# Ternary weights of a feed-forward layer made in pieces during the attention ahead of it, and its layer norm in two groups

### What is the reference?

```python
x = x + _L0_xattn_ref(_layernorm(x), ctx_1024, ctx_1024)   # 16 heads of 16, rotary, causal
x = x + _L0_ffn_ref(_layernorm(x), fast_b, w_fc, w_proj, u, v, gate)
x = x + _L1_xattn_ref(_layernorm(x), ctx_1024, ctx_1024, ...)
x = x + _L1_ffn_ref(_layernorm(x), ...)

def _bitlinear(x, w_latent):
    scale = clip(mean(abs(w_latent), axis=1, keepdims=True), 1e-05, None)
    tern = clip(round(w_latent / scale), -1.0, 1.0)
    return x @ (tern * scale).T

def _L0_ffn_ref(x, fast_b, w_fc, w_proj, u, v, gate):      # 256 -> 1024 -> 256, rank 16
    h = _bitlinear(x, w_fc) + gate * (x @ v.T @ fast_b.T @ u.T)
    r = maximum(h, 0.0)
    return _bitlinear(r * r, w_proj)
```

### What was edited?

The work of VectorE on the two ternary matrices is cut into twelve pieces (half sums, half scalings, half cuts), one at the end of each of the steps 16 to 27; the small parts go to steps 27 to 29, the last operation of the ternary weights to step 29, the split of the low-rank matrix to step 30. Fifteen of the sixteen groups of turns are done inside steps 30 and 31. Eight more steps are written out instead of looped. The layer norm is done for tiles 0 to 27 inside the steps, with GpSimd's power in place of ScalarE's square root, and for the last four tiles at the start of the next block. The largest row scale is found by two turns through TensorE instead of GpSimd's reduction. The diff, without renumbered turns and declarations:

```diff
--- before.py
+++ after.py
@@ -92,9 +92,9 @@
     eng.wait_ge(sem, value)
-def steps(eng, step, count, per, ahead, behind):
-
-    last = (count - ahead) // per
+def steps(eng, step, count, per, ahead, behind, tail=0):
+
+    last = (count - ahead) // per - tail
     for o in range(-ahead, per):
         step(Tile(0, o, per, count))
     with eng.Fori(1, last) as it:
...
@@ -141,6 +141,18 @@
     c.link(nc.vector.tensor_tensor(lnw[:, 3, :], ve, vo, ALU.add))
     c.link(nc.vector.scalar_tensor_tensor(lnw[:, 4, :], lnw[:, 3, :], 1.0 / D, lnw[:, 2, :], ALU.mult, ALU.add))
+
+def layer_norm_scales(nc, dve, m, sqrt_turn, lo=0, hi=TILES):
+
+    layer_norm_variances(nc, dve, m, sqrt_turn, lo, hi)
+    layer_norm_ends(nc, dve, m, sqrt_turn, lo, hi)
+
+
+def layer_norm_ends(nc, dve, m, sqrt_turn, lo=0, hi=TILES):
+
+    lnw, rstd, nmr = m.lnw[:, :, lo:hi], m.rstd[:, lo:hi], m.nmr[:, lo:hi]
+    c = Chain(dve, m.ln_steps)
+    c.n = LN_STEPS * (sqrt_turn - 1) + LN_VAR
     dve.wait_ge(m.ln_sqrt, sqrt_turn)
     c.link(nc.vector.reciprocal(rstd, lnw[:, 5, :]))
@@ -159,6 +171,14 @@
     act.wait_ge(m.ln_steps, LN_STEPS * (turn - 1) + LN_VAR)
     nc.scalar.activation(m.lnw[:, 5, lo:hi], m.lnw[:, 4, lo:hi], ACT.Sqrt, bias=m.eps_t[:]).then_inc(m.ln_sqrt, 1)
+
+
+def layer_norm_powers(nc, pool, m, turn, lo=0, hi=TILES):
+
+    pool.wait_ge(m.ln_steps, LN_STEPS * (turn - 1) + LN_VAR)
+    nc.gpsimd.tensor_scalar(m.lnw[:, 5, lo:hi], m.lnw[:, 4, lo:hi], LN_EPS, None, ALU.add).then_inc(m.ln_eps, 1)
+    pool.wait_ge(m.ln_eps, turn - 2)
+    nc.gpsimd.tensor_tensor(m.lnw[:, 5, lo:hi], m.lnw[:, 5, lo:hi], m.half[:, lo:hi], ALU.pow).then_inc(m.ln_sqrt, 1)
 def attention(nc, A, m):
@@ -250,7 +270,13 @@
             "(t n p) d -> t p n d", p=P, n=TH * QB)
         x_dram = A["x"].rearrange("b (t p) d -> b p t d", p=P)
         c_dram = A["ctx_1024"].rearrange("b (t p) d -> b p t d", p=P)
-        CONSTS = 14
+        CONSTS = 15
+        WRITTEN = 2
+        PIECES = {TILES - 16: ("sum", 0, 0), TILES - 15: ("sum", 0, 1), TILES - 14: ("sum", 1, 0), TILES - 13: ("sum", 1, 1),
+                  TILES - 12: ("scale", 0, 0), TILES - 11: ("scale", 0, 1), TILES - 10: ("cut", 0, 0), TILES - 9: ("cut", 0, 1),
+                  TILES - 8: ("scale", 1, 0), TILES - 7: ("scale", 1, 1), TILES - 6: ("cut", 1, 0), TILES - 5: ("cut", 1, 1)}
+        TURNS = {(TILES - 2, 2): (0, 3), (TILES - 2, 5): (3, 5), (TILES - 2, 7): (5, 7), (TILES - 2, 9): (7, 9),
+                 (TILES - 1, 1): (9, 11), (TILES - 1, 3): (11, 13), (TILES - 1, 7): (13, 15)}
         ATT_STEPS = 5
         PADS = 2
         ROT_STEPS = 4
@@ -322,7 +348,7 @@
                                      maxparts[:, near.slot2, w, :]).then_inc(maxrow_loaded[near.slot], 16)
             sp.wait_ge(consts, CONSTS)
-            steps(sp, step, TILES, RB, AHEAD, 1)
+            steps(sp, step, TILES, RB, AHEAD, 1, WRITTEN)
         @block.vector
         def _(dve):
@@ -417,24 +443,30 @@
                     for b in LOOK_STEPS[t.n]:
                         look(b)
+                if isinstance(t.it, int) and t.n in PIECES:
+                    wts.piece(weights, *PIECES[t.n])
+                if isinstance(t.it, int) and t.n == TILES - 5:
+                    wts.small_u(weights)
+                if isinstance(t.it, int) and t.n == TILES - 4:
+                    dve.wait_ge(rot_steps, ROT_STEPS * TILES)
+                    wts.small_v(weights)
                 if isinstance(t.it, int) and t.n == TILES - 3:
-                    wts.row_scales(weights, 0)
-                    wts.row_scales(weights, 1)
-                if isinstance(t.it, int) and t.n == TILES - 2:
-                    wts.small_parts(weights)
-                if isinstance(t.it, int) and t.n == TILES - 1:
-
                     dve.wait_ge(turned_ready, TILES)
                     dve.wait_ge(hi_ready, TILES)
                     dve.wait_ge(lo_ready, TILES)
-                    dve.wait_ge(rot_steps, ROT_STEPS * TILES)
-                    wts.ternary(weights, 0)
-                    wts.ternary(weights, 1)
+                    wts.whole(weights, 0)
+                    wts.small_rest(weights)
+                    dve.wait_ge(att_steps, ATT_STEPS * (TILES - TB))
+                    layer_norm_variances(nc, dve, m, 3, 0, TILES - TB)
+                    wts.whole(weights, 1)
+                if isinstance(t.it, int) and t.n == TILES - 2:
                     wts.low_parts(weights)
-
-            steps(dve, step, TILES, RB, AHEAD, 1)
+                    layer_norm_ends(nc, dve, m, 3, 0, TILES - TB)
+                if isinstance(t.it, int) and t.n == TILES:
+                    wts.largest_scale(weights, ps_misc)
+
+            steps(dve, step, TILES, RB, AHEAD, 1, WRITTEN)
             dve.wait_ge(att_steps, ATT_STEPS * TILES)
-            layer_norm_scales(nc, dve, m, 3)
             wts.hidden_bound(weights)
         @block.gpsimd
...
@@ -502,6 +535,8 @@
                     largest(1, B)
                 if POOL_OUT == 0 and t.plus(-1).inside():
                     add_out(t.plus(-1))
+                if isinstance(t.it, int) and t.n == TILES - 2:
+                    layer_norm_powers(nc, pool, m, 3, 0, TILES - TB)
                 if t.plus(5).inside():
                     rotate(t.plus(5))
                 if POOL_OUT == 1 and t.plus(-1).inside():
@@ -510,8 +545,7 @@
                     low_part(t.plus(4))
             pool.wait_ge(rope_loaded, 16)
-            steps(pool, step, TILES, RB, AHEAD, 1)
-            wts.largest_scale(pool)
+            steps(pool, step, TILES, RB, AHEAD, 1, WRITTEN)
         wts.list_turns()
@@ -583,13 +617,11 @@
                         load_v(t.plus(3))
                     if t.inside():
                         exps(t, e)
-                    if isinstance(t.it, int) and t.n == TILES - 1 and e == WEIGHTS_AT:
-                        wts.turns.scalar(act, 0, wts.LOW)
-
-            steps(act, step, TILES, RB, AHEAD, 1)
-            wts.turns.scalar(act, wts.LOW, wts.LOW + 4)
-            layer_norm_roots(nc, act, m, 3)
-            wts.turns.scalar(act, wts.LOW + 4)
+                    if isinstance(t.it, int) and (t.n, e) in TURNS:
+                        wts.turns.scalar(act, *TURNS[t.n, e])
+
+            steps(act, step, TILES, RB, AHEAD, 1, WRITTEN)
+            wts.turns.scalar(act, wts.GROUPS - 1)
         @block.tensor
         def _(pe):
@@ -656,11 +688,13 @@
                             weigh(t.plus(-1), k)
                     if t.inside():
                         exp_unit(t, e)
-                    if isinstance(t.it, int) and t.n == TILES - 1 and e == WEIGHTS_AT:
+                    if isinstance(t.it, int) and (t.n, e) in TURNS:
                         pe.wait_ge(max_done, NM * TILES)
-                        wts.turns.tensor(pe, 0, wts.LOW)
-            steps(pe, step, TILES, RB, AHEAD, 1)
-            wts.turns.tensor(pe, wts.LOW)
+                        wts.turns.tensor(pe, *TURNS[t.n, e])
+            steps(pe, step, TILES, RB, AHEAD, 1, WRITTEN)
+            pe.wait_ge(maxlo_ready, TILES)
+            wts.turn_largest(pe, ps_misc)
+            wts.turns.tensor(pe, wts.GROUPS - 1)
 def rope_tables():
...
@@ -760,27 +796,33 @@
             sp.dma_start(self.gw_raw[32 * k:32 * k + NH], A[f"L1_xattn_{name}gate_w"].rearrange("h (k d) -> h k d", d=D)).then_inc(loaded["gates"], 16)
             sp.dma_start(m.gate_bias[32 * k:32 * k + NH], A[f"L1_xattn_{name}gate_b"].unsqueeze(1)).then_inc(loaded["gates"], 16)
-    def row_scales(self, c, which):
+    def piece(self, c, what, which, half):
         nc, raw, size = self.nc, (self.fc_raw, self.pj_raw)[which], self.sizes[which]
-        c.eng.wait_ge(self.loaded[("fc", "pj")[which]], 16)
-        c.link(nc.vector.tensor_reduce(size[:, 0, :], raw[:], AX.X, ALU.add, apply_absolute_value=True))
-        c.link(nc.vector.tensor_scalar(size[:, 1, :], size[:, 0, :], 1.0 / raw.shape[2], 1e-5, ALU.mult, ALU.max))
-        self.ready["scales", which] = c.link(nc.vector.reciprocal(size[:, 2, :], size[:, 1, :]))
-
-    def ternary(self, c, which):
-
-        nc, raw, size, tern = self.nc, (self.fc_raw, self.pj_raw)[which], self.sizes[which], self.tern[which]
-        for b in range(raw.shape[1]):
-            c.mark(nc.vector.tensor_scalar(raw[:, b, :], raw[:, b, :], size[:, 2, b:b + 1], MAGIC, ALU.mult, ALU.add))
-        c.sync()
-        c.link(nc.vector.tensor_scalar(raw[:], raw[:], -MAGIC, 1.0, ALU.add, ALU.min))
-        self.ready["tern", which] = c.link(nc.vector.tensor_scalar(tern, raw[:], -1.0, None, ALU.max))
-
-    def small_parts(self, c):
-
-        nc, m, v_size, relu_size = self.nc, self.m, self.v_size, self.relu_size
-        fc_size, pj_size = self.sizes
+        n = raw.shape[1] // 2
+        here = raw[:, half * n:(half + 1) * n, :]
+        if what == "sum":
+            if half == 0:
+                c.eng.wait_ge(self.loaded[("fc", "pj")[which]], 16)
```

(79 more changed lines are left out.)

### Where does the old version spend its time?

One profiled execution on the slowest core, in us unless ns is written; L12 is line 12 of the kernel. 1 busy time (PEld: TensorE's weight loads), 2 busy tenths in 40 slices (PEclk: granted clock), 3 DMA queues, 4 the chain that ended last, 5 costly groups with the idle time before them and its releaser, 6 DMA issues. The chain is left out here.

```text
span 1054.7 us, 19823 instructions
## 1 busy us (share of the span) xinstructions
PE 851.3 (81%) x6178; PEld 507.4 (48%) x6178; DVE 803.7 (76%) x1467; ACT 629.8 (60%) x1216; POOL 440.9 (42%) x399
## 2 busy tenths in 40 slices
PE   0188999999999983788998698499999997268598
PEld 0144555555555532355555453376666675223255
DVE  4676888888888885477887755648888888859875
ACT  4146877877877764556664365765555557246590
POOL 4735666667667210354444310333333330089300
PEclk9998999999999986799999999598998998579889
DMA  9335434444434300000000020000000000000012
GB/s 317 91 78 144 102 87 95 97 88 95 98 87 97 72 1 1 1 1 1 1 0 1 4 88 7 1 1 2 2 1 0 0 1 1 0 1 1 0 60 99
DMA packets 109573, 48.14 MB, mean 46 GB/s; under 512 B 73273, under 2 KB 104633, under 8 KB 109513
## 3 DMA queue, kind: packets, MB, share of 16 engines
q1 hardware_dynamic: 43464, 43.19, 14.5%
q10 hardware_dynamic: 66048, 4.20, 3.9%
HBM read 34.26 MB, written 12.58 MB: 44 GB/s over the span
## 5 line engine op out<-in xcount | busy, mean ns | idle before, releaser
L566 ACT ACTIVATE probs<-ps_exp,tile_scale 128x512 f32<-128x512 f32 x320 | 209.5, 683 | 83.5 <-PE ps_exp L627 79.7
L374 DVE TENSOR_REDUCE rowmax<-ps_max 128x2 f32<-128x256 f32 (+3 forms) x256 | 199.5, 806 | 24.4 <-PE ps_max L611 23.5
L609 PE MATMUL ps_max<-ks,qs 96*128 96x384 f16 (+3 forms) x512 | 132.6, 316 | 56.3 <-DMA ks<-scratch 49.3
L626 PE MATMUL ps_exp<-qs,ks 98*128 98x384 f16 (+3 forms) x512 | 138.1, 310 | 8.9 <-ACT probs L566 8.1
L1074 POOL TENSOR_TENSOR square<-relu 128x512 f32<-128x512 f32 x64 | 77.0, 1206 | 100.0 <-ACT relu L1042 95.6
L1596 ACT ACTIVATE gate_sb<-c_g,a_t 128x128 f32<-128x128 f32 x256 | 73.0, 369 | 62.0 <-PE c_g L1790 58.3
L611 PE MATMUL ps_max<-mask_qk,ident 128*128 128x128 bf16 x512 | 105.6, 229 | 0.0
L627 PE MATMUL ps_exp<-mask_kq,ident 128*128 128x128 bf16 x512 | 98.3, 224 | 0.0
L609 PEld LDWEIGHTS ps_max<-ks,qs 96*128 96x128 f16 x512 | 51.2, 102 | 90.3 <-issue 51.0
L626 PEld LDWEIGHTS ps_exp<-qs,ks 98*128 98x128 f16 x512 | 50.8, 99 | 90.0 <-issue 41.5
L640 PE MATMUL ps_out<-probs,vs 128*32 128x512 f32 (+3 forms) x1024 | 90.9, 451 | 2.6 <-issue 1.5
(11 more groups left out here) (354 smaller groups left out, 1980.1 us busy)
## 6 DMA issues: line engine op xcount, KB each, us to landing
scratch<-parts SPq DMA_DIRECT2D x32, 256.0 KB, 2.0
qs<-scratch SPq DMA_DIRECT2D x64, 128.0 KB, 3.3
c_sb<-in_ctx SPq DMA_DIRECT2D x8, 512.0 KB, 8.8
x_sb<-in_x SPq DMA_DIRECT2D x8, 512.0 KB, 8.8
vs<-in_ctx ACTq DMA_DIRECT2D x32, 128.0 KB, 3.9
ks<-scratch SPq DMA_DIRECT2D x32, 128.0 KB, 3.5
ks<-scratch SPq DMA_DIRECT2D x64, 64.0 KB, 3.3
out<-x_sb SPq DMA_DIRECT2D x8, 512.0 KB, 2.9
```

Of the source, the lines that this page charges most:

```text
L374: nc.vector.tensor_reduce(rowmax[:, t.slot2, :].rearrange("p (g i) -> p g i", i=QB)[:, 2 * h:2 * h + 2, i], ps_max[n % 2][:, :, 0:P * (i + ...
L566: nc.scalar.activation(probs[:, prob_slot(t, e), :], ps_exp[e % 2][:], ACT.Exp, scale=tile_scale[:, t.slot:t.slot + 1]).then_inc(exp_done, 1)
L609: nc.tensor.matmul(o, qs[0:MAX_AT, t.slot, g, P * i:P * (i + 1)], ks[0:MAX_AT, t.slot, g, 0:P * (i + 1)], start=True, stop=False)
L626: nc.tensor.matmul(o, ks[:, t.slot, g, P * j:P * (j + 1)], qs[:, t.slot, g, P * j:POS], start=True, stop=False)
```

### How fast was the old version?

| | |
|---|---|
| time, median of 3 (lowest to highest) | 1056.63 us (1055.29 to 1061.12) |
| time of the profiled execution | 1056.45 us |
| its span | 1054.7 us |
| mean granted TensorE clock | 0.917 |
| busy: TensorE / VectorE / ScalarE / GpSimd | 851.3 / 803.7 / 629.8 / 440.9 us |

### What did the forecast say?

TensorE was taken to set the pace in the steps where the pieces land, at 9.73 us each. The terms 5 - 6.5 - 1 = -2.5 us gave 1054.1 us, range 1048 to 1060.

### Did it help?

The edit cost 0.86% of the run time.

| | before | after |
|---|---|---|
| time, median of 6 runs each (lowest to highest) | 1058.67 us (1055.29 to 1061.59) | 1066.52 us (1065.39 to 1068.69) |
| ratio to before, with its 95% interval | | 1.0086 (1.0066 to 1.0105) |
| span of the profiled execution | 1054.7 us | 1064.5 us |

A forecast was written before the change was run, and what follows sets the result against it.

The forecast's parts named there:

- the price of a piece: Pieces in steps 16 to 28: half a sum 1.15 us, four scalings 1.1 us, half a cut 0.62 us, by old rows.
- 5 us of lengthening: Steps 16 to 28: about 15 us of moved VectorE work, small parts included, lengthens the steps by 5 us.
- The slack: Steps taking pieces: VectorE idle 1.3 us per step, about 0.65 us of it waiting for GpSimd, some 0.65 us fillable.
- the small parts in steps 28 and 29: Predicted for steps 27 and 28: small parts counted within the 5 us of lengthening, without a size of their own.
- The gain at the end: Attention's end: last output turn 6.5 us earlier than 404.06 us; behind it 1 us net gain.
- The strongest way to the other side: Piece steps: VectorE's slack unusable, pieces delay TensorE's maxima, all 15 us lengthen steps, about 1064 us; chance of slower 0.12.

### Why was the prediction wrong?

- **The main cause of the measured outcome.** The kernel took 1066.52 us instead of 1058.67 us because VectorE's scalings and cuts of the ternary weights were put where GpSimd rotates, and the two engines wait for each other. In steps 20 to 26 four scalings took 2.65 us instead of 1.1, half a cut 1.36 us instead of 0.68. Steps 16 to 27 grew by 14.3 us. With GpSimd's rotation and low parts cut to an eighth (which leaves the attention of these tiles incomplete), and VectorE's work left in its place, they grew by only 4.4 us, so GpSimd is behind 9.9 us of the loss. The kernel then took 1056.93 us. With the scalings and cuts moved to a stretch of the step where GpSimd is idle, and GpSimd's work whole, it took 1057.90 us. The Trainium skill (SBUF — State Buffer, Who interferes with whom) states that VectorE in a two-port mode and GpSimd share one pair of ports, that the first to issue holds it for its whole instruction, and that tensor_scalar can enter such a mode while tensor_reduce never does on trn2. By that rule the trace agrees in these steps: the scaling of 0.73 us took 1.36 us when it started 0.03 us behind a GpSimd addition of 0.84 us, GpSimd's next operation took 1.61 instead of 1.15 us, and the half sum took 1.21 us with and without GpSimd's work. Waiting out the whole addition would have made the scaling about 1.5 us (an estimate: 0.81 us to the end of the addition and 0.73 us), so the size fits only roughly. Which ports a form uses no trace here shows, and the rule does not carry over to each instruction of GpSimd in this trace: beside a power of 5.05 us a cast of VectorE kept its 0.68 us (last section). That it is a wait, and not only a slower rate of VectorE, shows best in the small operation of eight columns behind the sums. In the kernel after it starts inside a subtraction of GpSimd and ends 0.03 us behind it:

```profile
253.44 1.15 POOL L521 TENSOR_TENSOR parts<-heads_t,parts 128x512 f16<-128x512 f32 x1
```
```profile
253.90 0.72 DVE L809 TENSOR_SCALAR fc_size<-fc_size 128x8 f32<-128x8 f32 x1
```

  With GpSimd's work cut to an eighth it took 0.17 us.
- **The step that failed: the price of a piece.** The prediction counted 5 us of lengthening for the steps that take up the new work; steps 16 to 29 grew by 18.7 us. Of these 9.9 us are GpSimd's hold-up, which was put at nothing; 4.4 us came in steps 16 to 27 without it, and 4.4 us in steps 28 and 29. The prices had been taken from the attention's end in the kernel before (eight scalings 2.18 us, a cut of 2,048 columns 1.23 us). GpSimd was idle there. The timeline of GpSimd in the kernel before shows it:

```profile
405.14 0.62 POOL L494 TENSOR_TENSOR att_n<-att,att_rec 128x256 f32<-128x256 f32 x1 [18.81 <-DVE att_rec L394]
```

  It had waited 18.81 us, through all the scalings and cuts. The steps that the pieces went to have GpSimd busy 75.24 of 117.97 us, and its rotation falls on the end of the step, where the pieces were put.
- **The slack was about as large as counted.** The prediction gave VectorE 0.65 us of usable idle time a step, and had the four steps with a half sum and the two with four scalings outgrow it by 0.5 to 1 us each, those with a cut hardly. With GpSimd's work cut, the steps with a half sum grew by 0.7 us each, those with four scalings by 0.4 us, and the other six by 0.1 us.
- **A loss that follows from the first.** Behind a piece of 2.65 us TensorE has to wait for a maximum. Its timeline in step 20 of the kernel after:

```profile
288.82 0.40 PE L641 MATMUL ps_max<-ks,qs 96*128 96x256 f16 x1 [1.91 <-DVE rowmax L400]
```

  Its granted clock over the step was 0.87, against 1.00 before. With the four scalings at 1.11 us, in the idle stretch of GpSimd, the granted clock over steps 16 to 27 is 1.00 again.
- **A second miss: the small parts in steps 28 and 29.** In the count of 5 us the steps with sums and scalings take at least 3 us, so at most 2 us were left for the small parts; steps 28 and 29 grew by 4.4 us together, 3.4 us of it in step 28. There 2.7 us of small parts stand in one lump behind the last maxima, and GpSimd is idle beside them. TensorE's timeline in the kernel after shows what it did:

```profile
377.74 0.39 PE L641 MATMUL ps_max<-ks,qs 96*128 96x256 f16 x1 [1.89 <-DVE rowmax L400]
```

  It waited 1.89 us for a maximum. Two windows of the kernel after follow its granted clock (the third column from the end):

```profile
374.50:379.50 5.00, 3.11 (x27) 1.31 (x25) 4.00 (x12) 1.95 (x3) 0.00 (x0) 0.79 0.00 0
379.50:384.50 5.00, 5.00 (x32) 3.25 (x28) 3.14 (x8) 2.78 (x5) 1.34 (x2) 0.52 0.00 0
```

  Behind the wait the clock stands at 0.52, near the lower of its two levels, 1.2 GHz of 2.4. With the scalings and cuts moved or left out these two steps still grew by 3.0 us, and with GpSimd's work cut by 4.4 us; why these differ stays open. That the lump is the cause is read from the trace and not shown by a run: no kernel split it.
- **The gain at the end came nearly as forecast.** The last turn of the output was to come 6.5 us earlier, and steps 30 and 31 shrank by 5.7 us; behind it 1 us was expected and 0.9 us came. A further 1.6 us in the feed-forward layer was not forecast, and what gives it stays open.
- **The strongest way to the other side** was named: no usable slack, all 15 us lengthen the steps, 1064 us. The time came close to that by coincidence: the slack was there, and the work had grown.

The sum with the measured terms: 18.7 us lost in steps 16 to 29, against 5.7, 0.9, 1.6 and 0.7 us gained, makes 9.8 us; the 0.7 us fall ahead of step 16, and no run explains them. With the scalings and cuts where GpSimd is idle, no difference to the kernel before is left: the ratio was 1.0002 (0.9979 to 1.0025). The gain of 2.5 us that was forecast was not seen there either; steps 28 and 29 still took 3.0 us more.

### What carries over to other kernels?

An operation's time is read from a row together with what the other engines did at that moment; VectorE's tensor_scalar measured beside an idle GpSimd is not its price beside a busy one. Before VectorE's work is put into its idle time, look in the timeline of GpSimd for the stretch in which it rests, and put the scalings there; the half sums here kept their 1.21 us beside GpSimd. The length of one lump between the maxima that TensorE waits for counts as well: the two lumps of 2.65 us and the one of 2.7 us lengthened their steps by about 3 us each, with a granted clock of 0.84 to 0.88 over the step, and the pieces of 1.36 us by less than 1 us.

### What did the runs show of the hardware?

The hold-up reaches tiny operations too: a tensor_scalar of eight columns took 0.72 us beside GpSimd's subtraction and 0.17 us without it. GpSimd's power is slow where it replaces ScalarE's square root; its timeline in the kernel after shows both:

```profile
397.17 5.05 POOL L181 TENSOR_TENSOR lnw<-lnw,half 128x28 f32<-128x28 f32 x1
...
424.30 1.04 POOL L181 TENSOR_TENSOR lnw<-lnw,half 128x4 f32<-128x4 f32 x1
```

The first is hidden behind VectorE's low-rank parts; the second stands on the path to the feed-forward layer, where ScalarE's square root over 32 columns took 0.32 us before.

Not every instruction of GpSimd holds VectorE up. While the first power runs, VectorE's cast of 1,024 columns takes 0.68 us, as it does in the kernel before, where GpSimd is idle at that point; the kernel after, then the kernel before:

```profile
399.11 0.68 DVE L917 CAST low_part<-heads_t 128x1024 bf16<-128x1024 f32 x1
```
```profile
396.55 0.68 DVE L857 CAST low_part<-heads_t 128x1024 bf16<-128x1024 f32 x1
```

The cast is as fast as half a cut is with GpSimd idle (1,024 columns in 0.68 us). What sets the power apart from the additions and the subtraction that hold VectorE up no run here shows.
